# Adaptive-norm attention-scan and expert block on one core: the first pair's routing through other PSUM tiles and positions, and the opening's norms at other steps with the output weight on GpSimd

**Profile.** How to read it: one execution, slowest core, us unless ns; L and a number is a source line. 1 busy time by engine, 2 the same in 40 slices (tenths; PEclk the granted TensorE clock), 3 DMA queues, 4 the chain that set the end, 5 groups by cost and what they waited for, 6 DMA issues and landing times. The chain is left out here.

```text
span 900.9 us, 12024 instructions
## 1 busy us (share of the span) xinstructions
PE 709.1 (79%) x3910; PEld 534.2 (59%) x3910; DVE 612.4 (68%) x877; ACT 269.2 (30%) x670; POOL 665.0 (74%) x499
## 2 busy tenths in 40 slices
PE   6678998889988888889865667767655699999981
PEld 4567776656556555555444445434333699999971
DVE  6677799999999999999977666876556630000033
ACT  3332322222222222222221211122111546656640
POOL 7887599988898898889883566568885627777761
PEclk9888999989899989999878856777777879999996
DMA  9900011101111111111100000011114237787773
GB/s 273 198 26 24 24 47 47 47 24 48 48 47 34 38 47 47 37 35 47 48 10 14 24 23 24 23 42 42 44 44 112 62 90 204 207 236 224 222 264 151
DMA packets 56515, 73.14 MB, mean 81 GB/s; under 512 B 7156, under 2 KB 32804, under 8 KB 56456
## 3 DMA queue, kind: packets, MB, share of 16 engines
q1 hardware_dynamic: 50728, 62.76, 24.9%
q0 software_dynamic: 4544, 9.38, 2.9%
q10 hardware_dynamic: 1184, 0.24, 0.1%
HBM read 34.72 MB, written 16.66 MB: 57 GB/s over the span
## 5 line engine op out<-in xcount | busy, mean ns | idle before, releaser
L1025 PE MATMUL ps_h<-terms,eye 128*128 128x512 f32 x480 | 255.3, 689 | 92.6 <-DVE terms L1414 92.6
L618 POOL TENSOR_TENSOR prod<-left,keys 128x768 f32<-128x768 f32 x160 | 285.9, 1811 | 18.2 <-DMA left<-ident_row 14.2
L1025 PEld LDWEIGHTS ps_h<-terms,eye 128*128 128x128 f32 x480 | 101.3, 222 | 220.4 <-issue 209.4
L1414 DVE TENSOR_TENSOR terms<-att,ps_v 128x1024 f32<-128x1024 f32 x120 | 138.9, 1212 | 33.4 <-PE ps_v L1036 33.1
L1354 DVE TENSOR_REDUCE score<-prod 128x48 f32<-128x1536 f32 x80 | 137.1, 1745 | 32.3 <-POOL prod L618 32.3
L627 POOL TENSOR_TENSOR q_sb<-left,z 128x512 f32<-128x512 f32 x78 | 97.2, 1268 | 79.0 <-DVE z L1390 78.9
L880 ACT ACTIVATE z_sq<-ps_h 128x512 f32<-128x512 f32 x80 | 47.8, 597 | 295.6 <-PE ps_h L1025 295.6
L679 POOL DMA_INDIRECT back_y<-prod,back_row x78 | 76.6, 982 | 43.0 <-ACT prod L942 23.4
L1542 DVE TENSOR_TENSOR v_sb<-v_sb,q_sb 128x1024 f32<-128x1024 f32 x4 | 4.9, 1224 | 138.4 <-DMA q_sb<-back_y 138.4
L1036 PEld LDWEIGHTS ps_v<-w_scan,both_t 128*128 128x128 f32 x640 | 83.3, 206 | 22.7 <-issue 14.1
L1036 PE MATMUL ps_v<-w_scan,both_t 128*128 128x128 f32 x640 | 85.9, 292 | 7.3 <-ACT counts L914 4.5
(11 more groups left out here) (203 smaller groups left out, 926.6 us busy)
## 6 DMA issues: line engine op xcount, KB each, us to landing
w_now<-in_L_ffn_w_dram SPq DMA_DIRECT2D x78, 256.0 KB
left<-q_sb SPq DMA_DIRECT2D x36, 224.0 KB
prod<-sorted_h SPq DMA_DIRECT2D x18, 260.0 KB, 3.8
sorted_h<-terms SPq DMA_DIRECT2D x2, 1300.0 KB, 20.4
sorted_h<-terms SPq DMA_DIRECT2D x2, 1235.0 KB, 18.5
x_sb<-in_L_attn_x_dram SPq DMA_DIRECT2D x4, 512.0 KB, 6.4
v_sb<-back_y SPq DMA_DIRECT2D x4, 512.0 KB, 4.3
q_sb<-back_y SPq DMA_DIRECT2D x4, 512.0 KB, 5.9
```

The source lines that it names most:

```text
L618: tt(prod[:, n % 2, :, l], l4[:, :, l:l + 1, :].to_broadcast([P, J, KEYS, HD]), keys[:], ALU.mult).then_inc(pool_prod, 1)
L1025: last = nc.tensor.matmul(ps_h[:, half], eye[:], terms[:, half * J // 2:(half + 1) * J // 2, :, m], start=(m == 0), stop=(m == KEYS - 1))
L1414: last = tt(terms[:, :, :, m], att[:, s, :, :, m:m + 1].to_broadcast([P, J, LANES, HD]), v4[:, :, 1 + m:2 + m].to_broadcast([P, J, LANES, ...
```

**Timings so far.**

| | before |
|---|---|
| time, median of 3 runs | 904.19 us (900.47 to 904.94) |
| the profiled execution: its time / its span | 902.69 us / 900.9 us |
| PE busy | 709.1 us (79%) |
| GpSimd (POOL) busy | 665.0 us (74%) |
| VectorE (DVE) busy | 612.4 us (68%) |
| ScalarE (ACT) busy | 269.2 us (30%) |

**Computes.**

```python
def _combine(left, right, W):                      # B, T, C = 4, 1024, 128; LANES = 4
    q, k = left lanes, right lanes
    v = ((left + right) @ W).reshape(B, T, LANES, hd)
    scores = jnp.einsum('btld,btmd->btlm', q, k) * hd ** (-0.5)
    att = jax.nn.softmax(scores, axis=-1)
    z = _rms_norm(jnp.einsum('btlm,btmd->btld', att, v)) / (1.0 + lane number)
    return left + z.reshape(B, T, C)

def _pscan2(x, W, identity):
    d = 1
    while d < T:
        shifted = jnp.concatenate([ident, x[:, :-d]], axis=1)
        x = _combine(shifted, x, W)
        d *= 2
    return x

def _reference_tuple_inner(x, W_up, W_v, W_proj, identity, W_scan_raw):
    U, _, Vt = jnp.linalg.svd(W_scan_raw, full_matrices=False)
    q = _pscan2(x @ W_up.T, U @ Vt, identity)
    return q * (x @ W_v.T) @ W_proj.T

def _L0_ffn_ref(x, gate_w, w1, w2):                # E = 8 experts, F = 512, TOP_K = 2
    probs = jax.nn.softmax(x @ gate_w, axis=-1)
    topw, topi = jax.lax.top_k(probs, TOP_K)
    topw = topw / topw.sum(axis=-1, keepdims=True)
    ...
    acc + cw[..., None] * (jax.nn.gelu(x @ w1_i) @ w2_i)

mod = (_silu(c) @ wmod).reshape(4, 6, 1, -1)       # sa, ca, ga, sb, cb, gb
ga, gb = sign(ga) * max(|ga|, 0.25), sign(gb) * max(|gb|, 0.25)
x = x + ga * attn(_layernorm(x) * (1 + ca) + sa)
x = x + gb * ffn(_layernorm(x) * (1 + cb) + sb)
```

**Patch.** Routing of the first pair. Before, a projection or a gate product was one block of work behind a stage: eight transposes into `ps_t`, a copy to `h_t`, eight products into `ps_v`, a copy out. Now it is two halves at two positions: `turn` transposes into `ps_v` behind a stage's added terms, and `apply` multiplies into `ps_t` right behind a stage's products. The items are spread over one more position, so that `placed` is 35, not 34. The scatters are five at each of the positions 36 to 39 (before: 6, 6, 7, 7, 6 at 35 to 39), and the remaining 12 are a `scatter` at position 39, which GpSimd does behind that position's last state and, by the order of the `put`s, ahead of `qv` of batch 2.

Opening. The gate row of the FFN (`gates_early`, VectorE, in steps 7 and 12) is gone, and `gate_rows` makes it behind the second pair's routing. `w_out` is made by GpSimd. Squares, variance and norm of batches 2 and 3 are one step earlier, the transposes and products of q and v stand at other gaps, the second half of batch 2's products comes behind the first stage's products, and `w_scan` is read straight from `ps_y`.

```diff
-        for b in range(LATE):
+        SPLIT = LATE - 1
+        for b in range(SPLIT):
             use_for_qv(b)
...
             put(at - 1, "qv", b0)
             if pair < PAIRS - 1:
-                put(at, "proj", b0)
-                put(at, "proj_out", b0)
+                put(at, "turn", "qv", b0)
                 put(at, "qv", b1)
+                put(at + 1, "apply", "proj", b0)
                 put(at + 1, "residual", b0)
                 put(at + 1, "variance_own", b0)
-                put(at + 1, "inverse_root", b0)
-                put(at + 1, "proj", b1)
-                put(at + 1, "proj_out", b1)
+                put(at + 1, "turn", "qv", b1)
+                put(at + 2, "apply", "proj", b1)
+                put(at + 2, "inverse_root", b0)
+                put(at + 2, "modulate", b0)
+                put(at + 2, "shift", b0)
                 put(at + 2, "residual", b1)
                 put(at + 2, "variance_own", b1)
-                put(at + 2, "inverse_root", b1)
-                put(at + 2, "modulate", b0)
-                put(at + 2, "shift", b0)
-                put(at + 2, "gate", b0)
+                put(at + 3, "turn", "h2", b0)
+                put(at + 3, "inverse_root", b1)
                 put(at + 3, "modulate", b1)
                 put(at + 3, "shift", b1)
-                put(at + 3, "gate", b1)
-                put(at + 4, "choose", pair)
-                put(at + 4, "second_exp", pair)
-                put(at + 4, "count", pair)
-                placed = at + 5
+                put(at + 4, "apply", "gate", b0)
+                put(at + 4, "turn", "h2", b1)
+                put(at + 5, "apply", "gate", b1)
+                put(at + 5, "choose", pair)
+                put(at + 5, "count", pair)
+                placed = at + 6
+                put(placed, "second_exp", pair)
                 put(placed, "weigh", pair)
                 put(placed, "place", pair)
-                for n, (start, end) in enumerate(((0, 6), (6, 12), (12, 19), (19, 26), (26, 2 * SLOTS))):
-                    put(placed + 1 + n, "scatter_early", pair, start, end)
+                for n in range(placed + 1, STAGES):
+                    put(n, "scatter_early", pair, (n - placed - 1) * SCATTERS, (n - placed) * SCATTERS)
+                put(STAGES - 1, "scatter", pair, (STAGES - 1 - placed) * SCATTERS, 2 * SLOTS)
...
-        SQUARE_STEP = (0, 1, 7, 8)
-        VAR_STEP = (1, 3, 8, 10)
-        NORM_STEP = (2, 4, 9, 11)
-        GATE_STEP = (7, 12)
+        SQUARE_STEP = (0, 1, 6, 7)
+        VAR_STEP = (1, 3, 7, 9)
+        NORM_STEP = (2, 4, 8, 10)
...
+            pool.wait_ge(gates_ready, 1)
+            pool.wait_ge(t_free, 3)
+            tt(w_out[:], mod[:, :, GA], w_t[:, 2:3].to_broadcast([P, B, C]), ALU.mult).then_inc(w_out_ready, 1)
             modulate_early(2, 7)
...
+            def turn(what, b):                                   # TensorE
+
+                pe.wait_ge((qv_ready if what == "qv" else h2_ready)[b], 1)
+                pe.wait_ge(v_free, v_use["turn", what, b])
+                for j in range(J):
+                    src = q_sb[:, b, j] if what == "qv" else h2[:, b % 2 * J + j, 0:C]
+                    last = nc.tensor.transpose(ps_v[:, j * P:(j + 1) * P], src, eye[:])
+                last.then_inc(v_full, 1)
+
+            def apply(what, b):
+
+                pe.wait_ge(v_free, v_use["turn", TURNED[what], b] + 1)
+                pe.wait_ge(t_free, t_use["apply", what, b])
+                if what == "proj":
+                    pe.wait_ge(w_out_ready, 1)
+                rhs, width = (w_out[:, b], C) if what == "proj" else (gate[:], E)
+                for j in range(J):
+                    last = nc.tensor.matmul(ps_t[:, j * width:(j + 1) * width], h_t[:, j * P:(j + 1) * P], rhs,
+                                            start=True, stop=True)
+                last.then_inc(t_full, 2)
+
             both_transposed(0)
-            for n in range(positions):
-                if n < STAGES:
-                    products(both_t, w_scan[:], order[n], C, order[n])
+            pe.wait_ge(w_scan_ready, 1)
+            for n in range(STAGES):
+                products(both_t, w_scan[:], order[n], C, order[n])
+                if n == 0:
+                    for i in range(4, 8):
+                        qv_piece(SPLIT, i)
+                run_beside(n, {"apply": apply})
                 if n + 1 < STAGES and not waits_for_neighbour(n + 1):
                     both_transposed(n + 1)
-                if n < STAGES:
-                    add_terms(n)
+                add_terms(n)
+                run_beside(n, {"turn": turn, "count": count})
                 if n + 1 < STAGES and waits_for_neighbour(n + 1):
                     both_transposed(n + 1)
...
+                if k == POLAR_STEPS - 1:
+                    after(step(nc.vector.tensor_copy(w_scan[:, 0:HD], ps_y[:, 0, 0:HD])))
+                    break
                 nc.vector.tensor_copy(polar[:, 0], ps_y[:, 0, 0:P]).then_inc(next_copied, 1)
...
-                if k in GATE_STEP:
-                    gated = gates_early(GATE_STEP.index(k))
-                if k == GATE_STEP[-1]:
-                    dve.wait_ge(t_free, 3)
-                    dve.wait_ge(gates_ready, 1)
-                    tt(w_out[:], mod[:, :, GA], w_t[:, 2:3].to_broadcast([P, B, C]), ALU.mult).then_inc(w_out_ready, 1)
...
```

More of the change, by code:

```diff
@@ L56, in adaln_block @@
     CHUNK = 4
+    SCATTERS = 5
     WEIGHT_BUFFERS = 4
@@ L285, in adaln_block @@
         LATE, LATE_AT = B - 1, 1
-        for b in range(LATE):
+        SPLIT = LATE - 1
+        for b in range(SPLIT):
             use_for_qv(b)
+        t_use["h", SPLIT] = 2 * len(t_use) + T_EARLY
+        v_use["q", SPLIT] = len(v_use) + V_EARLY
         beside = {}
@@ L359, in adaln_block @@
                 put(at, "place", pair)
+                put(at, "gate_rows")
                 put(at, "scatter", pair, 0, 2 * SLOTS)
@@ L404, in adaln_block, with use_for_turns, use_for_applies @@
         h_users = [(("h", b), ("q", b)) for b in range(B)]
+        TURNED = {"proj": "qv", "gate": "h2"}
+        def use_for_turns(n):
+            for kind, *of in beside.get(n, ()):
+                if kind == "turn":
+                    v_use["turn", *of] = len(v_use) + V_EARLY
+                if kind == "count":
+                    v_use["count", of[0]] = len(v_use) + V_EARLY
+        def use_for_applies(n):
+            for kind, *of in beside.get(n, ()):
+                if kind == "apply":
+                    t_use["apply", *of] = 2 * len(t_use) + T_EARLY
+                    h_users.append((("turn", TURNED[of[0]], of[1]), ("apply", *of)))
         t_use[order[0]] = 2 * len(t_use) + T_EARLY
+        t_use["v", SPLIT] = 2 * len(t_use) + T_EARLY
         for n in range(positions):
@@ L408, in adaln_block @@
                 v_use[order[n]] = len(v_use) + V_EARLY
[L409 to L412, removed]
+                use_for_applies(n)
+                if n + 1 < STAGES:
+                    t_use[order[n + 1]] = 2 * len(t_use) + T_EARLY
+                use_for_turns(n)
+                if n == LATE_AT:
+                    use_for_qv(LATE)
+                continue
             for kind, *of in beside.get(n, ()):
@@ L430, in adaln_block @@
         MEAN_STEP = (-1, 0, 5, 6)
-        SQUARE_STEP = (0, 1, 7, 8)
-        VAR_STEP = (1, 3, 8, 10)
-        NORM_STEP = (2, 4, 9, 11)
-        GATE_STEP = (7, 12)
+        SQUARE_STEP = (0, 1, 6, 7)
+        VAR_STEP = (1, 3, 7, 9)
+        NORM_STEP = (2, 4, 8, 10)
         WEIGHT_STEP = 4
-        def transpose_step(b):
-            return 3 * b + 5
+        TURN_GAP = (17, 27, 36)
+        TURN_OUT, Q_OUT, V_OUT = (5, 8, 11), (7, 10, 13), (8, 11)
         SPREAD = 112
@@ L857, in _ @@
                         inverse_root(b)
[L858 to L865, removed]
+                    if b < LATE and k == Q_OUT[b]:
+                        q_out(b)
+                    if b < SPLIT and k == V_OUT[b]:
+                        v_out(b)
+                for b in range(LATE):
+                    if k == TURN_OUT[b]:
+                        evacuate(h_t[:], ("h", b))
             def root_guess(n):
@@ L888, in transposed_out, with h_t_free, turn_out, apply_out @@
             def transposed_out(use):
-                at = [key for key, _ in h_users].index(use)
-                act.wait_ge(v_full, v_use[h_users[at - 1][1]] + 1)
+                h_t_free(use)
                 evacuate(h_t, use)
+            def h_t_free(use):
+                reader = h_users[[key for key, _ in h_users].index(use) - 1][1]
+                if reader in v_use:
+                    act.wait_ge(v_full, v_use[reader] + 1)
+                else:
+                    act.wait_ge(t_full, t_use[reader] + 2)
+            def turn_out(what, b):
+                h_t_free(("turn", what, b))
+                act.wait_ge(v_full, v_use["turn", what, b] + 1)
```

(95 more changed lines are left out.)

**Effect.** Faster: a run takes 1.3% less time than it did.

The changed kernel takes 890.88 us (median of 4 runs, 887.24 to 894.49) against 903.73 us for the kernel before on the same occasions: ratio 0.9871, 95% interval 0.9842 to 0.9900. It is 13 us faster, 1.3%, and the interval leaves out 1; 37 us had been forecast, and 853 to 885 us as the range. A gain of under 2% is what the prediction's chances call "the same", to which it gave 0.04.

What follows compares the result with a forecast made beforehand. It took program order to bound the scan between 465 and 575 us, GpSimd the scatter stages, and VectorE's work between polar steps the opening. 28 + 13 - 11 + 7 = 37 us faster, 867 us; 853 to 885 in 8 of 10 cases.

Steps and rivals of the forecast that it cites:

- the same: Whole kernel: the outcome of neither faster nor slower, given chance 0.04, beside 0.93 faster and 0.03 slower.
- 28 from waits in the routing: Scan, 465 to 575 us: halves placed where both PSUM tiles are idle return nearly all of VectorE's 29.8 us wait.
- 13 from the scatters and a wait for the count of experts: Scatter stages, GpSimd the limit: fewer scatters at 1.27 us each take off up to 15 us; 13 counted with count's wait.
- 7 from the opening: Opening: VectorE's gate row and output weight between two polar steps, about 6 us; 7 with the spared last copy.
- 11 at the tail: Tail: twelve scatters ahead of the last qv make it about 15 us later, some 4 slack; 11 lost in full.
- the strongest case against: Routing: halves hold ps_v and ps_t as long, four waits return elsewhere, scatters gain only later losses; about 912 us, slower 0.03.

**Why the prediction was wrong.**

The measured change is 903.7 to 890.9 us, ratio 0.987. The forecast was 867 us, 37 us faster: 28 from waits in the routing, 13 from the scatters and a wait for the count of experts, 7 from the opening, less 11 at the tail. The direction was right, and each of the four places did what had been said of it in kind; the step that failed is that the time of a removed wait was booked as gain, and this one term was enough to miss the range.

**The main cause: the time that VectorE no longer waited was spent on exclusion by GpSimd.** The forecast took the 29.8 us that VectorE had waited in four stages for the values in `ps_v` as time to be had, nearly in full, because no wait was left behind them. The waits did go, to nothing. But in each of these stages GpSimd makes four products, 7.1 us in all. Before, they ran beside the end of the wait and beside VectorE's mix, whose operations read one input from PSUM and take 3.48 us either way, and were mostly done when the first pair's norm work began. Now the mix comes earlier, and the norm work runs beside the products; its operations with two SBUF inputs hold or are held by a product: one on eight columns takes 1.58 to 1.73 us instead of 0.17, a scaling 2.79 instead of 1.22. The Trainium skill states this in "SBUF — State Buffer": a VectorE instruction with two SBUF inputs contends with a GpSimd instruction that reads SBUF (section "Who interferes with whom"), and the second of the two to issue is blocked until the first has finished (section "Summary: rules for kernel authors"). The trace agrees: 1.58 to 1.73 us is about the length of a product (7.08 / 4 = 1.77).

The trace of the kernel before had shown the sign of it. The two operations on 512 columns that the opening was to be rid of took 2.71 and 2.82 us beside GpSimd's work, where another with two inputs of this size had taken 0.69 us earlier in the opening:

```profile
40.74 0.69 DVE L1299 TENSOR_TENSOR z<-mod,z 128x512 f32<-128x512 f32 x1
```

From the start of VectorE's work beside the scan, right behind a stage's mix, to the next score reduction, in us:

| VectorE's work beside the scan | before | after | longer |
|---|---|---|---|
| residual and variance, batch 0 | 7.6 | 9.3 | 1.7 |
| residual and variance, batch 1, modulation of batch 0 | 9.4 | 16.3 | 6.9 |
| modulation, batch 1 | 3.0 | 9.1 | 6.1 |
| choice of experts | 4.0 | 8.5 | 4.4 |
| weights and places of the rows | 7.1 | 10.0 | 2.9 |
| sum | | | 22.0 |

The forecast wanted 28 + 13 = 41 us from the stages 30 to 39 and they gave 18.9; 41 - 22.0 = 19.0. VectorE's whole account of these stages says the same: its waits fell by 41.2 us, from 74.1 to 32.9, and the same number of operations took 22.1 us longer, 170.7 against 148.6. Two runs show that this is the cause and not a coincidence of the record. With VectorE made to wait until the products of two of these stages were done, its operations fell to 0.17 and 1.22 us and the kernel took 892.3 us against 890.9 (ratios to the kernel before 0.989 and 0.987), though 6.8 us of idle time had been put into each of the two stages. With the products of the same two stages cut to an eighth, which leaves out work that the result needs, the stages fell from 29.2 to 23.5 and from 22.0 to 16.6 us and the kernel to 880.1 us, ratio 0.974. Both runs are of the second and third row of the table, 13.0 of the 22.0 us; the other three rows, 9.0 us, rest on the two traces alone.

**The scatters.** Fewer scatters in the scan's last stages were to take time from GpSimd's path. They did: from scaled state 35 to 39 it is 71.3 us, 81.0 before, 9.7 us less. The rest of the 13 us did not come: the weights and places of the rows, which the change moved one stage later, take 10.0 us there beside the products instead of 7.1.

**The tail.** Twelve scatters ahead of the last `qv` were to cost 11 us, in full. They cost 12.9: the first residual starts 17.7 us behind the last scaled state instead of 4.1, and VectorE is idle for 13.96 us before it. With `qv` put ahead of the scatters, and nothing else changed, the kernel took 880.7 us, ratio 0.975, and the tail had its old length, 205.7 us against 206.1. The step held. Against the last scaled state `qv` came 16.6 us later, where 15 had been counted, and about 3 us of that were slack, where 4 had been counted.

**The opening.** 6 us of VectorE's gate row and output weight between two polar steps, and 1 for a spared copy, made 7. The opening alone gave 5.1 us (897.4 against 902.5, ratio 0.994), with nothing lost later. The miss is in taking the operations' durations for the step's saving. The polar step that had held them went from 9.2 us (61.39 to 70.58) to 4.4 (62.33 to 66.69), 4.8 less, as in what is left of the step VectorE is idle between TensorE's products; the last step went from 3.6 to 2.2 us to the weight's last operation. That is 6.3 us. The profiled execution of the changed kernel came 0.9 us later to the step that had held them; half a microsecond of that it was late before the changed work began, at the seventh step, and the rest is not traced further. That leaves 5.3, and 5.0 at the first scaled state.

**The other side.** That the two halves would make the old waits anew was the strongest case against. The wait for `ps_v` came back nowhere. VectorE's waits for ScalarE's part of the root grew from 0.8 to 4.7 us in the stages 30 to 39, and against that its waits for products fell from 31.2 to 20.0 us.

**What to carry to other kernels.**

Before the removal of a wait is booked as a gain, look at what the other engines do during it: here VectorE's work with two SBUF inputs, once beside GpSimd's products, was done at about one operation for each product, so that a wait as long as the products was worth next to nothing, and short operations took ten times as long. Within one engine's queue, put what the critical path waits for ahead of work that has slack: here one place in the order of GpSimd's items was worth 10 us of 891, nearly as much as the whole change.

**What the runs showed of the hardware.**

How coarse the exclusion is was not expected. It goes by whole instructions, so that it is the length of GpSimd's instruction and not of VectorE's that counts: VectorE's three small operations took 1.58, 1.73 and 1.73 us beside products of 1.77 us, and 0.17, 0.31 and 0.31 us beside products of 0.36 us (1.42 / 4). A reduction of one SBUF input was not held: in stage 30 of the changed kernel it took its 1.22 us in the midst of the products, between 471.19 and 480.25 us, next to two-input operations of 2.41 and 2.71.

```profile
471.67 2.41 DVE L1320 SCALAR_TENSOR_TENSOR v_sb<-stat,x_sb 128x1024 f32<-128x1024 f32 x1
474.12 2.71 DVE L1511 TENSOR_TENSOR q_sb<-v_sb 128x1024 f32<-128x1024 f32 x1
476.87 1.22 DVE L1513 TENSOR_REDUCE stat<-q_sb 128x8 f32<-128x1024 f32 x1
```

It works the other way too: beside these two operations the four products took 9.06 us instead of 7.08:

```profile
471.19 9.06 POOL L642 TENSOR_TENSOR prod<-left,keys 128x768 f32<-128x768 f32 x4 [2.11 <-DMA left<-ident_row]
```

The Trainium skill has both in "SBUF — State Buffer", section "Who interferes with whom": a VectorE instruction with at most one SBUF input, outside the two-port modes, does not contend, and the order of issue decides who is blocked. The trace agrees with the first by the reduction's 1.22 us. It fits the second, as short operations of VectorE were held and left the products at 7.08 us, and two long ones both were held and made the products longer.

Not every operation with one SBUF input was free, though. A copy of eight columns took 1.59 us beside the products of the changed kernel, and 0.17 us before, where none was running:

```profile
589.16 1.59 DVE L1564 COPY expert_end<-run_total 128x8 f32<-128x8 f32 x1
```

```profile
586.04 0.17 DVE L1501 COPY expert_end<-run_total 128x8 f32<-128x8 f32 x1
```

The traces do not show which mode it ran in.
